# Attention run-in of a post-norm transformer block: query order of the maxima, row transfers, halves and lead

## The edit

The matmul of a maximum takes as weights every fourth query of its 512, so that partition p of the four columns of `max_neg` holds queries 4p to 4p+3, and the row of a unit is sent in two transfers of 128 pieces of 16 bytes (before: four transfers of 128 pieces of 4 bytes to one half, then one more from that half to the other). `LEAD` is 27 in place of 31. Maxima take alternate key halves, and the two halves of a PSUM pair now hold the same 512 columns of both key halves; scores take alternate halves too. The state sums are dealt to four column groups and joined by one matmul with `quad_sum`, behind two maxima. The level products are placed every six maxima from the fourth on. A matmul whose result is not used (`keep_busy`) stands behind each second maximum. The attention biases come in one transfer in place of eight.

```diff
 HALF_TILES = NT // HALVES
 MAX_JOBS = TC * NCH
-LEAD = 2 * MAX_JOBS - 1
+LEAD = 2 * MAX_JOBS - 5
 WEIGH_LAG = 3
...
 QK_ORDER = [("k", 2), ("k", 3), ("q", 0), ("q", 1), ("k", 0), ("k", 1)]
 V_TILES = 2 * TC
-LEVELS_STRIDE = 2 * QUAD
+TOGETHER = 4
+LEVELS_FIRST, LEVELS_STRIDE = QUAD, 6
 WARM_UPS = 2
...
+
+
+def tile_of(k):
+
+    return k % HALVES, k // HALVES
+
+
+def rows_sent(n):
+
+    return 16 * HALVES * (TC // TOGETHER) * (n // 2)
+
+
+def half_of(m):
+
+    return (m + LEAD + 1) % HALVES
...
     run_in.append(("states",))
+    made = 0
     for m in range(LEAD):
-        if m % LEVELS_STRIDE == 0:
-            act_at["levels", m // LEVELS_STRIDE] = len(act_at)
-            run_in.append(("level_states", m // LEVELS_STRIDE))
+        if m == HALVES:
+            run_in.append(("join_states",))
+        if m % LEVELS_STRIDE == LEVELS_FIRST and len(act_at) < NCH:
+            act_at["levels", len(act_at)] = len(act_at)
+            run_in.append(("level_states", len(act_at) - 1))
         block(m, run_in)
-        if m % LEVELS_STRIDE == LEVELS_STRIDE // 2 - 1:
-            run_in.append(("levels", m // LEVELS_STRIDE))
+        if m % HALVES and m > LEVELS_FIRST:
+            run_in.append(("keep_busy",))
+        if made < len(act_at) and ((m + 1 - LEVELS_FIRST) % LEVELS_STRIDE == LEVELS_STRIDE // 2 or m == LEAD - 1):
+            run_in.append(("levels", made))
+            made += 1
     for n in range(UNITS_A):
...
         bo = sb("b_o", [T, BRANCHES, DH])
         qk_f = sb("qk_f", [DH, C])
+        state_parts = sb("state_parts", [T, DH])
         xs = sb("x_smooth", [DH, S])
-        mpart = [sb(f"max_part{i}", [T, TC, HALVES]) for i in range(2)]
+        mpart = [sb(f"max_part{i}", [T, TC, KEYS // C]) for i in range(2)]
         mneg = [sb(f"max_neg{i}", [T, TC], F32R) for i in range(2)]
...
                              (lin[:, :], a["holt_in"]), (lstate[:, :, :], a["holt_state"])):
                 sp.dma_start(dst, src).then_inc(holt_loaded, 16)
+            sp.dma_start(sel[:, :], a["quad_sum"]).then_inc(sel_loaded, 16)
...
                 sp.wait_ge(max_neg, n + 1)
-                row = qs[MAX_ROW:MAX_ROW + 1, h, c * C:(c + 1) * C].bitcast(F32)
-                for t in range(TC):
-                    sp.dma_start(row[:, t * T:(t + 1) * T], mneg[n % 2][:, t:t + 1].bitcast(F32)
-                                 ).then_inc(rows_turned[n % 2], 16)
-
-                sp.wait_ge(rows_turned[n % 2], 16 * TC * (n // 2 + 1))
-                sp.dma_start(qs[SIDE + MAX_ROW:SIDE + MAX_ROW + 1, h, c * C:(c + 1) * C].bitcast(F32), row
-                             ).then_inc(rows_loaded[n % 2], 16)
+                for t in range(0, TC, TOGETHER):
+                    for row in range(MAX_ROW, 128, SIDE):
+                        sp.dma_start(qs[row:row + 1, h, c * C + t * T:c * C + (t + TOGETHER) * T].bitcast(F32),
+                                     mneg[n % 2][:, t:t + TOGETHER].bitcast(F32)).then_inc(rows_loaded[n % 2], 16)
...
                 if n == 0:
                     for dst, src in ((ident[:, :], a["identity"]), (bo[:, :, :], a["bias_o"]),
-                                     (sel[:, :], a["quad_sum"]), (wo[:, :, :], a["w_branch"][:, :, 3 * DH:4 * DH])):
+                                     (wo[:, :, :], a["w_branch"][:, :, 3 * DH:4 * DH])):
                         sp.dma_start(dst, src).then_inc(const_loaded, 16)
...
                 branch, c, h = unit_of(m // MAX_JOBS)
                 j = m % MAX_JOBS
-                half, t, kc = 1 - j // HALF_TILES, j % HALF_TILES // 2, m % 2
+                half, t, kc = half_of(m), j // 2 % TC, j // 2 // TC
+                side = m % 2
                 if j == 0 and c == 0:
                     wait_stacked(pe, h, branch + 1)
-                if kc == 0:
+                if side == 0:
                     banks = dve_banks(("max", m // 2))
                 banks = p_dve[DVE_AT["max", m // 2] % PAIRS]
-                q0, row = c * C + t * T, SIDE * half
-                done = nc.tensor.matmul(banks[:, kc, :], qs[row:row + MAX_ROW, h, q0:q0 + T],
+                q0, row = c * C + t // TOGETHER * TOGETHER * T + t % TOGETHER, SIDE * half
+                done = nc.tensor.matmul(banks[:, side, :], qs[row:row + MAX_ROW, h, q0:q0 + (T - 1) * TOGETHER + 1:TOGETHER],
                                         ks[row:row + MAX_ROW, h, kc * C:(kc + 1) * C], start=True, stop=True)
-                if kc:
+                if side:
                     done.then_inc(dve_full, 1)
...
                 if k == 0:
-                    pe.wait_ge(rows_loaded[n % 2], 16 * (n // 2 + 1))
+                    pe.wait_ge(rows_loaded[n % 2], rows_sent(n + 2))
...
                 _, c, h = unit_of(n)
                 bank = p_act[ACT_AT["score", step_of(n, k)] % SCORES]
-                row, key = SIDE * (k // HALF_TILES), k % HALF_TILES * T
+                half, tile = tile_of(k)
+                row, key = SIDE * half, tile * T
                 nc.tensor.matmul(bank[:, :], ks[row:row + SIDE, h, key:key + T],
...
                     pe.wait_ge(dve_read, DVE_AT["v", branch, NT - V_TILES] + 1)
                 for j in range(QUAD):
-                    col = ((quad * QUAD + j) * H + h) * VW
+                    half, tile = tile_of(quad * QUAD + j)
+                    col = ((half * HALF_TILES + tile) * H + h) * VW
                     last = nc.tensor.matmul(p_av[32 * j:32 * j + 2 * DK, :], va[branch][:, col:col + 2 * DK],
...
                 nc.tensor.matmul(p_av[0:2 * NT, 0:DH], carry[:, :], first[:, :], start=True, stop=False)
                 for c in range(NT):
-                    last = nc.tensor.matmul(p_av[0:2 * NT, 0:DH], lout[:, c, :], hx[:, c, :], start=False, stop=(c == NT - 1))
+                    j = c % QUAD
+                    last = nc.tensor.matmul(p_av[32 * j:32 * j + 2 * NT, 0:DH], lout[:, c, :], hx[:, c, :],
+                                            start=(0 < c < QUAD), stop=(c >= NT - QUAD))
                 last.then_inc(states_summed, 1)
+
+            def join_states():
+
+                pe.wait_ge(parts_taken, 1)
+                pe.wait_ge(sel_loaded, 16)
+                nc.tensor.matmul(p_av[0:2 * NT, DH:2 * DH], sel[:, :], state_parts[:, :], start=True, stop=True
+                                 ).then_inc(states_joined, 1)
+
+            def keep_busy():
+
+                nc.tensor.matmul(p_av[:, 2 * DH:3 * DH], xT[:, 0:T], xT[:, 0:DH], start=True, stop=True)
...
                     pe.wait_ge(act_read, ACT_AT["levels", NCH - 1] + 1)
-                    pe.wait_ge(const_loaded, 4 * 16)
+                    pe.wait_ge(const_loaded, 3 * 16)
                 for t in range(TC):
...
             jobs = {"max": max_scores, "o_sum": sum_quads, "o_tok": outputs_to_tokens,
-                    "o_feat": outputs_to_features, "project": project_out, "v": project_v, "y_turn": turn_first, "level_states": level_of_states, "levels": levels, "turn": levels_to_tokens, "states": sum_states,
+                    "o_feat": outputs_to_features, "project": project_out, "v": project_v, "y_turn": turn_first, "level_states": level_of_states, "levels": levels, "turn": levels_to_tokens, "states": sum_states, "join_states": join_states,
+                    "keep_busy": keep_busy,
...
                 act.wait_ge(states_summed, 1)
-                nc.scalar.activation(states[:, :], p_av[0:2 * NT, 0:DH], ACT.Copy).then_inc(states_set, 1)
+                nc.scalar.activation(state_parts[:, :], p_av[:, 0:DH], ACT.Copy).then_inc(parts_taken, 1)
+
+            def take_joined():
+
+                act.wait_ge(states_joined, 1)
+                nc.scalar.activation(states[:, :], p_av[0:2 * NT, DH:2 * DH], ACT.Copy).then_inc(states_set, 1)
...
             jobs = {"o_sum": take_sums, "o_feat": take_features, "qk": take_qk, "levels": take_levels,
-                    "turn": take_turned, "states": take_states}
-
-            for h in range(H):
-                act.dma_start(bqk[h:DH:H, :, :], a["bias_qk"][h * DK:(h + 1) * DK, :, :]).then_inc(bias_loaded, 16)
+                    "turn": take_turned, "states": take_states, "join_states": take_joined}
+
+            act.dma_start(bqk[:, :, :], a["bias_qk"].rearrange("(h d) b x -> d h (b x)", h=H)).then_inc(bias_loaded, 16)
...
             nc.scalar.activation(o_rec[:, 0, :], o_rec[:, 0, :], ACT.Exp)
-            act.wait_ge(bias_loaded, 16 * H)
+            act.wait_ge(bias_loaded, 16)
             for i in range(QK_CHUNKS):
...
                     return
                 n, j = m // MAX_JOBS, m % MAX_JOBS
-                half, t = 1 - j // HALF_TILES, j % HALF_TILES // 2
+                t, kc = j // 2 % TC, j // 2 // TC
                 pair = full(("max", m // 2))[:, :, :].rearrange("p a c -> p (a c)")
-                nc.vector.reduce_max(mpart[n % 2][:, t, half:half + 1], pair, AX.X).then_inc(dve_read, 1)
+                nc.vector.reduce_max(mpart[n % 2][:, t, kc:kc + 1], pair, AX.X).then_inc(dve_read, 1)
```

(14 more changed lines are left out.)

## The computation

```python
def mha(xin, wq, bq, wk, bk, wv, bv, wo, bo):
    ...
    scores = jnp.einsum('bshd,bthd->bhst', q, k) * (1.0 / np.sqrt(DK).astype(np.float32))
    a = jax.nn.softmax(scores, axis=-1)
    o = jnp.einsum('bhst,bthd->bshd', a, v).reshape(b, s, DH)
    return o @ wo.T + bo
...
def step(carry, xt):
    level, trend = carry
    nl = alpha * xt + (1.0 - alpha) * (level + trend)
    nt = beta * (nl - level) + (1.0 - beta) * trend
    return ((nl, nt), nl)
...
x1 = layernorm(xh + mha(xh, wq1, bq1, wk1, bk1, wv1, bv1, wo1, bo1), g1, be1)
xs = holt(x, ALPHA, BETA)
xsh = xs[:, :, :DH]
x2 = layernorm(xsh + mha(xsh, wq2, bq2, wk2, bk2, wv2, bv2, wo2, bo2), g2, be2)
```

## Baseline

| | before |
|---|---|
| time, median of 3 runs | 671.74 us (670.58 to 694.81) |
| the profiled execution's own time | 667.94 us |
| its span on the slowest core (core 7) | 666.1 us |
| spans of the eight cores | 659.9 to 666.1 us |
| mean granted TensorE clock of the cores | 0.966 to 0.975 |
| TensorE (PE) busy | 624.9 us, 94% |
| VectorE (DVE) busy | 496.5 us, 75% |
| ScalarE (ACT) busy | 383.7 us, 58% |
| GpSimd (POOL) busy | 169.8 us, 25% |
| DMA | 38.00 MB, mean 57 GB/s |

### Profiler output for the unedited kernel

How to read it: one execution, slowest core, us unless ns; L and a number is a source line. 1 busy time by engine, 2 the same in 40 slices (tenths; PEclk the granted TensorE clock), 3 DMA queues, 4 the chain that set the end, 5 groups by cost and what they waited for, 6 DMA issues and landing times. The chain is left out here.

```text
span 666.1 us, 10000 instructions; the slowest of 8 cores (659.9 to 666.1 us)
## 1 busy us (share of the span) xinstructions
PE 624.9 (94%) x3606; PEld 351.4 (53%) x3606; DVE 496.5 (75%) x665; ACT 383.7 (58%) x726; POOL 169.8 (25%) x208
## 2 busy tenths in 40 slices
PE   7999999999999999999999999899897898999995
PEld 3653333433433333333333333498785787788884
DVE  4567897887888988888978886377877859654444
ACT  3006887777787777878868878567541242222221
POOL 3995101121395440000000001121104433233330
PEclk9957999999999999999999999899898989999998
DMA  7553110000143321100000000292003211123110
GB/s 193 155 152 104 37 37 1 1 2 1 43 131 95 111 65 38 32 1 1 1 2 1 1 1 1 65 318 78 0 10 104 64 32 54 60 64 96 63 32 31
DMA packets 39864, 38.00 MB, mean 57 GB/s; under 512 B 24310, under 2 KB 28424, under 8 KB 39784
## 3 DMA queue, kind: packets, MB, share of 16 engines
q1 hardware_dynamic: 35544, 28.17, 15.8%
q0 software_dynamic: 4016, 9.19, 4.5%
q10 hardware_dynamic: 256, 0.00, 0.0%
HBM read 23.51 MB, written 1.11 MB: 37 GB/s over the span
## 5 line engine op out<-in xcount | busy, mean ns | idle before, releaser
L572 DVE TENSOR_REDUCE max_part<-p_pair 128x1 f32<-128x1024 f32 x256 | 305.2, 1220 | 58.2 <-PE p_pair L318 56.7
L549 ACT ACTIVATE prob<-p_score 128x512 f32<-128x512 f32 x512 | 270.8, 605 | 79.6 <-PE p_score L334 79.5
L318 PE MATMUL p_pair<-k_rows,q_rows 63*128 63x512 f32 x512 | 203.2, 472 | 6.6 <-ACT prob L549 1.7
L334 PE MATMUL p_score<-q_rows,k_rows 64*128 64x512 f32 x512 | 207.0, 461 | 1.6 <-ACT prob L549 1.6
L318 PEld LDWEIGHTS p_pair<-k_rows,q_rows 63*128 63x128 f32 x512 | 87.2, 191 | 175.8 <-ACT prob L549 134.3
L350 PE MATMUL p_av<-prob,v_ones 128*32 128x512 f32 x1024 | 137.3, 607 | 2.7 <-ACT prob L549 0.7
L334 PEld LDWEIGHTS p_score<-q_rows,k_rows 64*128 64x128 f32 x512 | 89.5, 186 | 15.0 <-ACT prob L549 11.5
L1346 DVE TENSOR_TENSOR act_lo<-gated,act_hi 128x512 fp32r<-128x512 f32 x52 | 52.1, 1002 | 47.2 <-ACT act_hi L1235 46.8
L1250 ACT ACTIVATE gated<-p_unit 128x512 f32<-128x512 f32 x36 | 21.6, 599 | 107.5 <-PE p_unit L1045 81.3
L1627 POOL TENSOR_TENSOR gated<-gated,cw_all 128x512 f32<-128x512 f32 x32 | 45.5, 1424 | 112.0 <-ACT gated L1250 77.9
L1043 PE MATMUL p_unit<-h_feat,w_experts_high 128*128 128x512 f32 x144 | 58.5, 406 | 5.8 <-DVE gated L1338 5.7
(11 more groups left out here) (188 smaller groups left out, 698.0 us busy)
## 6 DMA issues: line engine op xcount, KB each, us to landing
cw_all<-cw_kept SPq DMA_DIRECT2D x32, 256.0 KB, 3.2
w_raw<-in_experts SPq DMA_DIRECT2D x17, 384.0 KB, 12.8
k_rows<-k_part SPq DMA_DIRECT2D x96, 64.0 KB, 2.1
q_rows<-y_feat POOLq DMA_DIRECT2D x96, 64.0 KB, 2.6
q_rows<-max_neg SPq DMA_DIRECT2D x128, 0.5 KB, 2.1
ff_raw<-in_ff POOLq DMA_DIRECT2D x8, 256.0 KB, 3.9
x_feat<-in_x_feat SPq DMA_DIRECT2D x4, 256.0 KB, 5.6
x_in<-in_x_own SPq DMA_DIRECT2D x2, 512.0 KB, 7.7
```

The lines of the kernel that those rows point to most:

```text
L318: done = nc.tensor.matmul(banks[:, kc, :], qs[row:row + MAX_ROW, h, q0:q0 + T], ks[row:row + MAX_ROW, h, kc * C:(kc + 1) * C], start=True, ...
L334: nc.tensor.matmul(bank[:, :], ks[row:row + SIDE, h, key:key + T], qs[row:row + SIDE, h, c * C:(c + 1) * C], start=True, stop=True).then_i ...
L549: nc.scalar.activation(prob[k // QUAD % 2][:, k % QUAD, :], bank[:, :], ACT.Exp, scale=1.0 / DK ** 0.5).then_inc(act_read, 1)
L572: nc.vector.reduce_max(mpart[n % 2][:, t, half:half + 1], pair, AX.X).then_inc(dve_read, 1)
```

## Expected

It took TensorE at half clock to bound the stretch before the first score: 12 us earlier there, some 3 us in first scores, about 1 taken back, sum -14 us; predicted 657.5 us, range 648 to 669.

## On the chip

Slower: a run takes 4.2% more time than it did.

The changed kernel takes 700.88 us (698.38 to 701.87; 671.46 before): 1.0415 times the time before, 95% interval 1.0371 to 1.0458. It is slower. Each kernel has some executions in which the cores of a die run at a lower clock; they are left out of the ratios and of the ranges here.

The account below looks back on a forecast made before the run.

Parts of the forecast that it names:

- The steady part I expect unchanged.: Steady part of attention: 0.73 us a step, two steps little above VectorE's 1.2 us for their pair; no change in time.
- the way to slower: Maxima's weight loads dearer than 184 ns: 60 ns on the path for 512 maxima, 31 us, about 689 us; slower 0.07.
- The first exponential 12 us earlier, if the clock holds.: Run-in: earlier maxima, overlapping in pairs at a held clock, bring the first score at about 37.5 us, 12 us earlier.
- the sum: Whole kernel: 12 us earlier first score, some 3 us in first scores, about 1 taken back by four moved maxima: -14 us.
- With a fallen clock, 4 to 7 us of gain in all.: Run-in: if the clock still falls, only 4 to 7 us of gain remain, about 666 us.
- this fallback: Run-in with the clock still falling: 4 to 7 us of gain left, about 666 us.
- VectorE sets the pace at full clock, first score at 37.5 us.: Run-in: 27 maxima are 13.5 reductions of 1.2 us on VectorE, 16.5 us, so first score at about 37.5.
- The 3 us that full clock was to save in the first scores: First scores after the run-in: running at full clock saves some 3 us.
- Maxima start at 21 instead of 24 us.: Run-in: column-grouped states, maxima ahead of their join and one bias transfer start maxima at 21, not 24.02 us.
- The rows stay hidden.: Steady part: a unit's row has some 12 steps, over 8 us, and fewer transfers, so it stays hidden.

## Review

### Why the prediction was wrong

**The main cause of the 29 us is the weight load of the maxima**, the first-pass matmuls from which VectorE takes each query's maximum. Each takes every fourth query as weights, one 4-byte value in 16 bytes. The load rose from 184 to 307 ns and lengthens the steady steps, in each of which one maximum and one score run on TensorE: four steps take 2.86 us instead of 2.62, a plain unit of 16 steps 11.48 us instead of 10.63, and attention's steady part 24.6 us more (373.05 to 397.64 on core 7). The kernel before with that query order and its row transfers alone took 697.98 us, 26 more than without; the changed kernel with every second query took 671.43 us, 29 less, with a load of 191 ns and 371.5 to 374.6 us for the steady part. The second cause is the run-in, 8.9 us longer on the slowest core: the clock fell earlier, and the idle matmuls (results not used, put in to keep TensorE busy) made the stretch at half clock longer.

The Trainium skill says, in "Advanced Engine Details and Errata", section "SBUF Cachelines", that SBUF has 16-byte lines and needs at least two hits on a line for full speed. The trace agrees: two values of a line at the 8-byte stride load in 191 ns, one at the 16-byte stride needs 307. The Trainium skill's page "SBUF — State Buffer", section "Door 1: The DMA port swizzle", gives a free stride of four fp32 values; this case measured 307 ns at exactly that stride, and the measurement decides.

Point by point:

- *"The steady part I expect unchanged."* This step failed, and it decided the direction. It set VectorE's 1.2 us for a pair against two steps of 0.73 us, and took the matmuls as given. The forecast named the dearer weight load only as the way to slower, at 0.07, with an assumed 60 ns on the path for each of 512 maxima, 31 us. The steady part lost 24.6 us, 48 ns for each of the 512, and 53 ns for each maximum of a plain unit. What made it bite is that ScalarE already waited for TensorE's scores in the kernel before (0.56 us once in four steps, 70.2 us from 60 to 400 us), while TensorE stood idle only 6.0 us ahead of its maxima there. So what lengthens TensorE's sequence lengthens the step. Of the 123 ns by which each load grew, 53 arrived in a step; the rest was hidden. How the load hides behind the matmuls around it is read from the trace; no run varied it.
- *The first exponential 12 us earlier, if the clock holds.* It came 8.9 us later on the slowest core. In all eight profiled cores the clock fell, on core 7 at 22 us instead of 30. At half clock the idle matmuls, which the sum had left out, stretch a round of six maxima and one chunk of the smoothing from 6.3 to 9.2 us. Taking them out alone brought 700.88 to 690.91 us.
- *With a fallen clock, 4 to 7 us of gain in all.* The run-in had the wrong sign with idle matmuls. Without them, at the 16-byte stride, the first exponential was at 43.8 to 48.4 us against 47.2 to 50.6 before, so the run-in gained only 2 to 3 us at either end of the range. With every second query and without idle matmuls the whole gain was 1.0%, some 6 us, of the size of this fallback; it took a stride and a run-in that the change does not have.
- *VectorE sets the pace at full clock, first score at 37.5 us.* Too early: where cores did keep full clock (every second query), the first exponential came at 42.2 to 43.9 us, since TensorE needs 5.1 us for a round that holds only 3.7 us of reductions. The 3 us that full clock was to save in the first scores were about 2: the first unit took 11.1 us on those cores and 12.3 to 13.3 us in the kernel before.
- *Maxima start at 21 instead of 24 us.* It held: 21.10 us on core 7. *The rows stay hidden.* It held too: with two transfers TensorE had no wait for them on any core, with four at most 2.2 us. With eight it waited 11 to 21 us on a core.

Whether the steady part owed anything to the order of the halves or to the lead of 27 is answered by the kernel with every second query: 371.5 to 374.6 us, against 372.1 to 373.1 before. With idle matmuls also gone it took 665.51 us, 1% less than the kernel before, which is what the rest of the change is worth with that shorter stride.

What stays open is why a core's clock falls in the run-in. Of 24 cores profiled with idle matmuls, 7 kept full clock there (none at the 16-byte stride, 6 of 8 at 8 bytes, 1 of 8 with neighbouring queries); of 40 profiled without them, none. The same kernel shows both on different cores. The page "TensorE: Matmul & The Clock Gate" of the Trainium skill, section "Why this matters for your kernels", ties a fall in mid-kernel to idle gaps of TensorE. The traces bear this out in the steady part: in the eight traces, all 22 falls between 70 and 410 us came during a TensorE wait of 1.5 us or more, or less than 2 us behind one; 8 more waits of that length had no fall, and cores without such a wait had none. In the run-in they do so only in part. On core 7 of the changed kernel the clock fell at 22 us, just behind 1.86 us in which TensorE waited for the keys, and on 8 of the 16 cores without idle matmuls at strides of 8 and 16 bytes it fell within 0.5 us of a wait of 0.5 to 0.6 us for VectorE. But on core 7 of the kernel before it fell at 30.4 us, with TensorE busy and its last wait of over 0.25 us, one of 0.35 us, 7 us back. And with every second query TensorE's only such wait was 0.8 us on core 0, which kept its clock, and 0.7 us on core 2, which lost it at 24 us. No run here isolated the cause.

### What to carry to other kernels

Before changing the order of a matmul's weights, look at their stride in bytes. A layout that makes a hidden transfer cheaper can be paid for in every weight load, so choose the shortest stride that still keeps the transfers hidden: here 8 bytes with four transfers, where 4 bytes with eight left TensorE waiting (with the five of the kernel before it never waited) and 16 bytes with two made the load dearer. Idle matmuls that are meant to keep a clock up cost more when the clock falls anyway (0.79 us each here, 0.49 us at full clock), and with eight cores the unluckiest one counts: time them where they fail, not where they work.

### What the runs showed of the hardware

- The weight load of 63 rows by 128 columns, 4 bytes each, took 184 to 188 ns with neighbouring columns, 191 to 193 ns at a stride of 8 bytes, and 306 to 311 ns at 16 bytes: a step, not a slope.
- The granted clock is 1.00 or 0.50 (2.4 or 1.2 GHz) and differs between cores that run the same instructions: in the kernel with every second query and idle matmuls six cores kept full clock from 14 us to the end of the run-in, while two spent about 27 and 41 us at half, which put 10 to 16 us between their first exponentials.
- In the steady part the clock fell only at waits of TensorE: 22 falls in eight traces, from 70 to 410 us, each during a wait of 1.5 us or more, or less than 2 us behind one. In the run-in it also fell with no wait of over 0.25 us in the 7 us ahead of it (core 7 of the kernel before, at 30.4 us).
- Each row transfer costs SyncE about 0.6 us to issue (eight in 4.99 us, two in 1.10 us), whatever its size of 0.5 to 2 KB.
